# Nine masked products per block instead of ten, stores of dense tiles and edge sums issued from ScalarE, and ten columns fetched row by row instead of eight

## The chip, the core and the metric

One NeuronCore of a Trainium2 chip runs the whole program. The metric is device time in microseconds (us), as the median of three runs of the same kernel. TensorE is PE in the profile, VectorE is DVE, ScalarE is ACT, GpSimd is POOL and SyncE is SP. SP computes nothing here: it issues DMAs in program order, and a semaphore wait on SP holds up all that is written behind it.

## What is computed

A graph layer with 50,000 nodes of 64 features, 25,000 edges sorted by destination and 10 relation types, followed by a residual add and a layer norm of every node:

```python
proj = jnp.einsum('ni,rio->nro', nfeat, relation_weight)      # 10 matrices of 64 x 64
t_r, h_r = proj[src, etype], proj[dst, etype]
att = jnp.sum(t_r * jnp.tanh(h_r + efeat), axis=-1)
a = segment_softmax(att, dst)
h_nb = segment_sum(nfeat[src] * a[:, None], dst)
out = leaky_relu((nfeat + h_nb) @ res_fc_w.T) + leaky_relu((nfeat * h_nb) @ res_fc2_w.T)
x = layernorm(x + out)
```

Here segment_softmax is a softmax over the edges of one destination (in the source: segment_max, exp, segment_sum and a division).

## The kernel before, in words

The edges lie in 128 partitions of 196 consecutive columns, so one **column** is 128 edges, one per partition, and one **block** is eight columns (25 blocks, the last of four). The nodes lie in 49 **dense tiles** of 1,024 rows. A node without edges needs only the dense part; a node with edges is overwritten later by its edge result.

The program is one software pipeline of steps s = -1 to 28, written out by hand per engine. In step s the masked products of block s run, the softmax and running sums of block s-1, and the output part of block s-2, with up to three dense tiles between them (steps -1 to 15). Without dense tiles (from step 16 on) a step has less work.

**Relation types.** `turn_in(s)` transposes the gathered source and destination rows of block s into `xT_ps`. For each relation r, DVE's `mask(s, r)` (L962) makes a copy of them in which all columns of another type are zero: it compares `typ` (the types of the block, sent to all partitions) with r and multiplies. PE's `quad(s, r)` multiplies the copy with the matrix `w_rel[:, r]` and adds into `t_ps` and `h_ps`. There are ten masks and ten quads per block, in a ring of four copies `xm`. `mask(s, 0)` waits for `xT_done` and for `typ_in`, the landing of `typ`.

**SP's loop.** In step s SP issues in this order: `load_typ(s + 1)` (L342, 512 KB into `typ`, after all masks of step s-1), `load_e(s + 2)` (L356, L357, L359), and then, between each other, three loads of dense input `load_x` (L317), three stores of dense results `store_o` (L323, each waits for ACT's normalization of its tile), six chunks of `rows_at`, and last `store_hist(s - 1)` (L363), the running sums `es` of a block. `rows_at` (L389) fetches the destination rows of one column per row block, one row of 256 bytes per DMA: a **chunk** is one load of eight addresses from SBUF into registers (L386) and eight DMAs. A column is 16 chunks. The columns fetched so are the last ones of the blocks in `ROW_BLOCKS` (eight blocks); the chunks begin in step 1 and stand six to a step.

**POOL's list.** POOL issues all other gathers (L453, one indirect DMA per column and side: 384), then waits until every dense tile is stored (`o_stored`), then issues 196 scatters of edge results (L477, one per column, each block after `fmul_done`). After the scatter of block 20 it waits for all `hist` stores, gathers one row of `hist` per partition (`es_end`, L488), scatters the last four blocks, and ends with one scatter of `out_fix` (L494). `pace` adds waits on marks of PE's progress, so that POOL never runs too far ahead of it.

**ACT.** A step of ACT begins with `tanh`, then `dense_copy`, `heads`, `dense_norm` (L730), `dense_relu`, `weights` (L737) and so on. `final_out` writes `out_r` for the scatters.

Of the kernel before, what the change touches and what calls it, by code (L numbers as in the profile page):

```python
# [12 lines left out]
P = 128  # L13
DMA = 16
# [26 lines left out]
def gnn_resnorm(nc, x, src, dst, eattr, etype, relw, resw, resw2, out):  # L41
# [14 lines left out]
    def cols(s):  # L56
        return min(COLS, T - s * COLS)
# [15 lines left out]
    for s in range(-1, LAST + 1):  # L73
        for d in tiles(s)[0:1]:
            TR_DENSE[d], tr_uses = tr_uses, tr_uses + 1
        if 0 <= s - 2 < NS:
            for g in range(groups(s - 2)):
                TR_PAIR[s - 2, g], tr_uses = tr_uses, tr_uses + 1
        for d in tiles(s)[1:3]:
            TR_DENSE[d], tr_uses = tr_uses, tr_uses + 1  # L80
    LATE = (ND - 1) // 3 - 2
    ROW_BLOCKS = list(range(5, 25, 3)) + [24]
    CHUNK = 8
    PER_STEP = 6

# [11 lines left out]
    with ExitStack() as ctx:  # L97
# [44 lines left out]
        typ = sb("typ", [P, RT, COLS * P])  # L142
        xm = sb("xm", [P, RM, COLS * P])
        ea = sb("ea", [P, RE, COLS, D])
        es = sb("es", [P, RS, COLS, D])
# [47 lines left out]
        rows_in, ids_in = sems("rows_in", len(ROW_BLOCKS)), sem("ids_in")  # L193
        at_done = sem("at_done")
        typ_in = sems("typ_in", RT)
        e_in = sems("e_in", RE)
# [103 lines left out]
        def _(sp):  # L300
# [18 lines left out]

            def store_o(d):  # L320
                sp.wait_ge(dmul_done, d + 1)
                for a, b in x_parts(d):
                    sp.dma_start(out[d * DB + a * DR:d * DB + b * DR, :].rearrange("(p j) f -> p (j f)", j=DR), o_t[a:b, d % RO, :]  # L323
                                 ).then_inc(o_stored[d % RO], DMA)

            load_x(0)
# [10 lines left out]
            def load_typ(s):  # L337
                if not 0 <= s < NS:
                    return
                wait(sp, masked, (s - RT + 1) * R)  # L340
# [8 lines left out]
            def load_e(s):  # L349
# [11 lines left out]
            def store_hist(e):  # L361
                sp.wait_ge(chain_done, C_BEFORE[e + 1])
                sp.dma_start(hist.rearrange("(p c) f -> p c f", c=T)[:, e * COLS:e * COLS + cols(e), :],  # L363
                             es[:, e % RS, 0:cols(e), :]).then_inc(hist_stored[e % RS], DMA)

# [39 lines left out]
            for s in range(-1, LAST + 1):  # L405
                d = 3 * s + 3
                load_typ(s + 1 if s >= 0 else NS)
                load_e(s + 2 if s >= 0 else NS)
                rows_at((s - 1) * PER_STEP)
                for n in tiles(s - 2)[2:3]:  # L410
                    store_o(n)
                load_x(d + 4)
                rows_at((s - 1) * PER_STEP + 1)
                load_x(d + 5)
                rows_at((s - 1) * PER_STEP + 2)
                for n in tiles(s - 1)[0:2]:
                    store_o(n)
                rows_at((s - 1) * PER_STEP + 3)
                load_x(d + 6)
                rows_at((s - 1) * PER_STEP + 4)  # L420
                rows_at((s - 1) * PER_STEP + 5)
                if 0 <= s - 1 < NS:
                    store_hist(s - 1)

# [77 lines left out]
        def _(pe):  # L502
# [12 lines left out]
            def turn_in(s):  # L515
                pe.wait_ge(gathered[s % RX], sum(len(columns(n)) for n in range(s % RX, s + 1, RX)) * DMA)
                if s in ROW_BLOCKS:
                    pe.wait_ge(rows_in[ROW_BLOCKS.index(s)], P * DMA)
                wait(pe, masked, s * R)
# [27 lines left out]

            def quad(s, r):
                pe.wait_ge(masked, s * R + r + 1)
                if r == 0:  # L550
                    wait(pe, prod_done, s)
                b = (s * R + r) % RM
                n = cols(s) // 2 * P
                for h in range(2):
                    pe.matmul(t_ps[h * D:(h + 1) * D, 0:n], w_rel[0:D, r, :], xm[0:D, b, h * n:(h + 1) * n],  # L555
                              start=(r == 0), stop=(r == R - 1), skip_group_check=True)
                    mm = pe.matmul(h_ps[(1 - h) * D:(2 - h) * D, 0:n], w_rel[D:P, r, :], xm[D:P, b, (1 - h) * n:(2 - h) * n],  # L557
                                   start=False, stop=(r == R - 1), skip_group_check=True)
                mm.then_inc(quad_done, 1)
# [61 lines left out]
            pe.wait_ge(typeT_out, 2)  # L621
            pe.wait_ge(setup_m, 3)
            for s in range(-1, LAST + 1):
                main, e, f = 0 <= s < NS, s - 1, s - 2
# [44 lines left out]
                if s == NS:  # L669

                    pe.wait_ge(max_done, NS)
                    pe.wait_ge(masked, NS * R)
                    pe.matmul(xT_ps[:, 0:P], m_all[:, T:T + 1].to_broadcast([P, P]), ident[:, :],
                              start=True, stop=True).then_inc(fx_pe, 1)
# [25 lines left out]
        def _(act):  # L700

            def tanh(e):
# [22 lines left out]
            def dense_norm(d):  # L725
# [6 lines left out]
                ins.then_inc(dmul_done, 1)  # L732

            def weights(e):
# [58 lines left out]
            for s in range(-1, LAST + 1):  # L793
# [6 lines left out]
                if s == 0:  # L800
                    act.wait_ge(xT_done, 1)
                    act.copy(xfix[:, :], xsd[:, 0, 0, 1, :]).then_inc(xfix_done, 1)
                if D0 is not None:
                    dense_copy(D0)
# [28 lines left out]
                if quarters > 1 and f < LATE:  # L833
                    pair_out(f, 1)
                if D0 is not None:
                    dense_square(D0)
# [10 lines left out]
                if quarters > 3 and f < LATE:  # L847
                    pair_out(f, 3)
                if D1 is not None:
                    dense_square(D1)  # L850
# [23 lines left out]
        def _(v):  # L874
# [25 lines left out]
            for h in range(2):  # L900
                q = slice(h * D, (h + 1) * D)
                v.tensor_copy(bd_cat[q, 0, q], s_ps[q, 0:D]).then_inc(setup_w, 1)
                v.tensor_copy(bd_both[q, q], s_ps[q, D:2 * D]).then_inc(setup_w, 1)
            v.wait_ge(setup_w, 6)
            v.tensor_scalar(bd_relu[:, :], bd_both[:, :], 1.0 - SLOPE, None, ALU.mult).then_inc(setup_w, 1)
# [50 lines left out]
            def mask(s, r):  # L956
                n = cols(s) * P
                if r == 0:
                    v.wait_ge(xT_done, s + 1)
                    v.wait_ge(typ_in[s % RT], turn(s, RT) * DMA)  # L960
                wait(v, quad_done, s * R + r + 1 - RM)
                v.scalar_tensor_tensor(xm[:, (s * R + r) % RM, 0:n], typ[:, s % RT, 0:n], float(r), xT_ps[:, 0:n],  # L962
                                       ALU.is_equal, ALU.mult).then_inc(masked, 1)
# [145 lines left out]
            for s in range(-1, LAST + 1):  # L1109
# [26 lines left out]
                if main:  # L1136
                    mask(s, 4)
                if main:
                    mask(s, 5)
                if DP is not None:  # L1140
# [6 lines left out]
                if main:  # L1147
                    mask(s, 6)
                if on:
# [6 lines left out]
                if main:  # L1156
                    mask(s, 7)
                if on:
# [4 lines left out]
                if main:  # L1163
                    mask(s, 8)
                if D0 is not None:
# [6 lines left out]
                if main:  # L1172
                    mask(s, 9)
                if D1 is not None:
# [110 lines left out]
```

## Time and profile before

| | us |
|---|---|
| median of three runs | 757.95 (756.63 to 759.64) |
| the profiled execution, device time | 756.72 |
| its span, first to last instruction | 755.0 |

| engine | busy us | share of the span |
|---|---|---|
| DVE | 628.1 | 83% |
| POOL | 570.6 | 76% |
| PE | 570.4 | 76% |
| ACT | 484.4 | 64% |

SP has no busy time in this table, because issuing DMAs isn't counted as busy. What SP does is read from its timeline: each entry is the time at which it begins to issue, how long the issue takes, and how many DMAs of that line follow each other. POOL's small pauses named "issue" are time in which it waited for nothing that the profile shows.

### The profile page before, as it was taken

The numbers are of one execution on the slowest core, as the hardware profiler recorded it, in microseconds if no ns is written. First come the engines' busy times: TensorE is split into PE (matmuls) and PEld (weight loads), VectorE is DVE, ScalarE is ACT, GpSimd is POOL, SyncE is SP. The second block draws the span as 40 slices with busy tenths as digits, with TensorE's granted clock in tenths as the row PEclk, the third lists the DMA queues.
The fourth block names the chain that finished last, engine by engine and source line by source line (L and its number), as shares of the span: only waits on it lengthen the run. The fifth ranks groups of instructions, "written<-read, shape, count | busy, mean of one in ns | idle before, by whom it ended". The sixth has DMA issues, their size and how long they took to land. (4 is left out here: it accounts for less than half of the span.)

```text
span 755.0 us, 14910 instructions
## 1 busy us (share of the span) xinstructions
PE 570.4 (76%) x3948; PEld 312.4 (41%) x3948; DVE 628.1 (83%) x1118; ACT 484.4 (64%) x1432; POOL 570.6 (76%) x590
## 2 busy tenths in 40 slices
PE   1897888888888898888888887899988898853000
PEld 0652454454454454454454453444444444542000
DVE  2689899999999999999999999999998798862010
ACT  0376777778778788778778778755543545665040
POOL 6777777777777777777777777767777777777776
PEclk9999999999999999999999999999999999965555
DMA  5463434434434435434434424321222202100000
GB/s 124 102 193 85 123 99 138 116 107 137 124 100 138 125 96 139 124 97 139 137 84 138 121 56 123 96 72 36 76 75 75 76 28 88 42 32 17 19 18 16
DMA packets 49458, 70.44 MB, mean 93 GB/s; under 512 B 17450, under 2 KB 20966, under 8 KB 49374
## 3 DMA queue, kind: packets, MB, share of 16 engines
q1 hardware_dynamic: 30750, 52.33, 21.7%
q0 software_dynamic: 18624, 17.16, 11.0%
q8 instruction: 32, 0.52, 0.3%
q14 instruction: 52, 0.43, 0.2%
HBM read 45.61 MB, written 25.78 MB: 95 GB/s over the span
## 5 line engine op out<-in xcount | busy, mean ns | idle before, releaser
L453 POOL DMA_INDIRECT xsd<-in_x,ends_i x384 | 376.0, 979 | 117.9 <-issue 108.6
L555 PE MATMUL t_ps<-xm,w_rel 64*64 64x512 f32 (+1 forms) x1000 | 271.9, 627 | 41.7 <-DVE xm L962 40.8
L962 DVE SCALAR_TENSOR_TENSOR xm<-typ,xT_ps 128x1024 f32<-128x1024 f32 (+1 forms) x250 | 292.0, 1185 | 7.7 <-issue 7.7
L557 PE MATMUL h_ps<-xm,w_rel 64*64 64x512 f32 (+1 forms) x1000 | 271.7, 627 | 0.0
L477 POOL DMA_INDIRECT out<-out_r,row_i x196 | 191.5, 977 | 61.2 <-issue 57.3
L555 PEld LDWEIGHTS t_ps<-xm,w_rel 64*64 64x64 f32 x1000 | 53.6, 135 | 144.6 <-DVE xm L962 117.6
L572 PE MATMUL y_ps<-bd_cat,dT 128*128 128x256 f32 x392 | 97.2, 392 | 17.6 <-DVE zd L1024 14.7
L730 ACT ACTIVATE o_t<-zd,rstd 128x64 f32<-128x64 f32 x392 | 98.8, 337 | 14.7 <-DVE rstd L1046 14.6
L572 PEld LDWEIGHTS y_ps<-bd_cat,dT 128*128 128x128 f32 x392 | 72.0, 194 | 30.8 <-issue 12.9
L1004 DVE SCALAR_TENSOR_TENSOR es<-es,wd,wx 128x64 f32<-128x64 f32 x196 | 55.2, 282 | 11.3 <-DVE es L1004 0.5
L737 ACT ACTIVATE wd<-delta 128x16 f32<-128x16 f32 (+1 forms) x25 | 5.4, 216 | 88.5 <-DVE delta L992 88.5
L592 PEld LDWEIGHTS s_ps<-bd_both,uwT 128*128 128x128 f32 x224 | 30.0, 195 | 63.0 <-issue 50.8
L557 PEld LDWEIGHTS h_ps<-xm,w_rel 64*64 64x64 f32 x1000 | 53.7, 136 | 0.0
L582 PE MATMUL tr_ps<-ident,uw 128*128 128x128 f32 x196 | 33.9, 299 | 25.6 <-DVE uw L1056 10.0
L743 ACT ACTIVATE wx<-xsd,wd 128x64 f32<-128x64 f32 x196 | 52.1, 337 | 0.8
L592 PE MATMUL s_ps<-bd_both,uwT 128*128 128x128 f32 x224 | 40.3, 303 | 14.5 <-issue 14.5
L789 ACT ACTIVATE out_r<-zcf,rstd 128x64 f32<-128x64 f32 x196 | 49.1, 333 | 0.0
L582 PEld LDWEIGHTS tr_ps<-ident,uw 128*128 128x128 f32 x196 | 22.0, 148 | 64.7 <-issue 35.0
L782 ACT ACTIVATE sqf<-zcf 128x512 f32<-128x512 f32 (+1 forms) x25 | 15.3, 613 | 40.0 <-DVE zcf L1099 40.0
L1024 DVE TENSOR_TENSOR zd<-rd,y_ps 128x512 f32<-128x512 f32 x49 | 33.3, 679 | 9.2 <-ACT rd L716 9.2
L723 ACT ACTIVATE sqd<-zd 128x512 f32<-128x512 f32 x49 | 30.9, 630 | 12.6 <-DVE zd L1034 12.6
L776 ACT ACT_TABLE_LOAD x29 | 37.2, 1283 | 0.5
(155 smaller groups left out, 845.1 us busy)
## 6 DMA issues: line engine op xcount, KB each, us to landing
xsd<-in_x SPq DMA_DIRECT2D x1024, 0.2 KB
x_in<-in_x SPq DMA_DIRECT2D x48, 256.0 KB
typ<-typ_d SPq DMA_DIRECT2D x24, 512.0 KB
out<-o_t SPq DMA_DIRECT2D x48, 256.0 KB
xsd<-in_x,ends_i POOLq DMA_INDIRECT x384
hist<-es SPq DMA_DIRECT2D x24, 256.0 KB, 2.0
ea<-in_edge_attr SPq DMA_DIRECT2D x24, 224.0 KB
out<-out_r,row_i POOLq DMA_INDIRECT x196, 2.1
```

The source lines that it names most:

```text
L453: pool.indirect_dma_start(xsd[:, s % RX, j, side, :], None, x[:, :], bass.IndirectOffsetOnAxis(ap=ends_i[:, side, c:c + 1], axis=0),).then ...
L477: pool.indirect_dma_start(out[:, :], bass.IndirectOffsetOnAxis(ap=row_i[:, c:c + 1], axis=0), out_r[:, s % RW, j, :], None, bounds_check=t ...
L555: pe.matmul(t_ps[h * D:(h + 1) * D, 0:n], w_rel[0:D, r, :], xm[0:D, b, h * n:(h + 1) * n], start=(r == 0), stop=(r == R - 1), skip_group_c ...
L557: mm = pe.matmul(h_ps[(1 - h) * D:(2 - h) * D, 0:n], w_rel[D:P, r, :], xm[D:P, b, (1 - h) * n:(2 - h) * n], start=False, stop=(r == R - 1) ...
L572: mm = pe.matmul(y_ps[:, j * 2 * P:(j + 1) * 2 * P], dT[:, d % 2, j * P:(j + 1) * P], bd_cat.rearrange("p k f -> p (k f)"), start=True, st ...
L582: mm = pe.transpose(tr_ps[:, j * P:(j + 1) * P], uw[:, g * QUAD + j, :, :].rearrange("p k f -> p (k f)"), ident[:, :])
L592: mm = pe.matmul(s_ps[:, YQ + j * P:YQ + (j + 1) * P], uwT[:, q // 2, k * P:(k + 1) * P], bd_both[:, :], start=True, stop=True)
L730: ins = act.activation(o_t[:, d % RO, j * D:(j + 1) * D], zd[:, d % RZ, j * D:(j + 1) * D], ACT.Copy, scale=rstd[:, s % 2, d % 3, j:j + 1])
L743: ins = act.activation(wx[:, j, :], xsd[:, e % RX, j, 0, :], ACT.Copy, scale=wd[:, e % 2, 0, j:j + 1])
L789: ins = act.activation(out_r[:, f % RW, j, :], zcf[:, f % 2, j, :], ACT.Copy, scale=rstd[:, s % 2, 3, j:j + 1])
L962: v.scalar_tensor_tensor(xm[:, (s * R + r) % RM, 0:n], typ[:, s % RT, 0:n], float(r), xT_ps[:, 0:n], ALU.is_equal, ALU.mult).then_inc(mask ...
L1004: v.scalar_tensor_tensor(es[:, e % RS, j, :], old, wd[:, e % 2, 1, j:j + 1], wx[:, j, :], ALU.mult, ALU.add).then_inc(chain_done, 1)
```

## The change

Three things are changed together.

**Nine masks.** In the setup DVE subtracts the last relation's matrix from the nine others. In each block ACT copies the unmasked transposed rows to a new tile `xc` (`plain`), and PE multiplies `xc` with the last matrix; the nine masked products then add the differences. There are still ten quads per block; the plain one stands at place 4. `mask(s, 0)` now waits for `plain_done` in place of `xT_done`.

**Stores on ACT.** `store_o` and `store_hist` move from SP to ACT with their waits. `store_hist` now stands one step later.

**Ten columns row by row.** `ROW_BLOCKS` has ten blocks (5, 7, ... 23), and `PER_STEP` is eight chunks per step: 160 chunks in steps 1 to 20 in place of 128 in steps 1 to 22. POOL's list has 382 gathers.

```diff
+    RB = R - 1
+    PLAIN_AT = 4
-    ROW_BLOCKS = list(range(5, 25, 3)) + [24]
+    ROW_BLOCKS = list(range(5, 25, 2))
-    PER_STEP = 6
+    PER_STEP = 8
...
-                rows_at((s - 1) * PER_STEP)
-                for n in tiles(s - 2)[2:3]:
-                    store_o(n)
+                for n in range(3):
+                    rows_at((s - 1) * PER_STEP + n)
                 load_x(d + 4)
-                rows_at((s - 1) * PER_STEP + 1)
                 load_x(d + 5)
...
-                if 0 <= s - 1 < NS:
-                    store_hist(s - 1)
+                for n in range(6, PER_STEP):
+                    rows_at((s - 1) * PER_STEP + n)
...
+            def quad(s, at):
+                plain = at == PLAIN_AT
+                r = RB if plain else at - (at > PLAIN_AT)
+                if plain:
+                    pe.wait_ge(plain_done, s + 1)
+                else:
+                    pe.wait_ge(masked, s * RB + r + 1)
...
+            def plain(s):
+                n = cols(s) * P
+                act.wait_ge(xT_done, s + 1)
+                wait(act, quad_done, (s - 1) * R + PLAIN_AT + 1 if s > 0 else 0)
+                act.copy(xc[:, 0:n], xT_ps[:, 0:n]).then_inc(plain_done, 1)
...
+                for n in tiles(s - 2)[2:3]:
+                    store_o(n)
+                if 0 <= s - 2 < NS:
+                    store_hist(s - 2)
                 if 0 <= e < NS:
                     weights(e)
...
             def mask(s, r):
                 if r == 0:
-                    v.wait_ge(xT_done, s + 1)
+                    v.wait_ge(plain_done, s + 1)
```

SP, one pass of its loop with dense tiles, before. `row_ids` holds the addresses, `xsd` the fetched rows, `o_t` the dense results, `es` the running sums; "waits" names the semaphores:

```order
L342 DMA typ<-typ_d 128x1024 [waits masked]
L356 DMA ea<-in_edge_attr 112x512 [waits eadd_done]
...
L386 TENSOR_LOAD row_ids
L389 DMA xsd<-in_x 1x256 x8
L323 DMA out<-o_t 128x512 [waits dmul_done]
L317 DMA x_in<-in_x 128x512 [waits tr_in]
...
L323 DMA out<-o_t 128x512 [waits dmul_done] x2
L386 TENSOR_LOAD row_ids
L389 DMA xsd<-in_x 1x256 x8
```

And the same stretch now:

```order
L344 DMA typ<-typ_d 128x1024 [waits masked]
L358 DMA ea<-in_edge_attr 112x512 [waits eadd_done]
...
L383 TENSOR_LOAD row_ids
L386 DMA xsd<-in_x 1x256 x8
L325 DMA x_in<-in_x 128x512 [waits tr_in] x2
L383 TENSOR_LOAD row_ids
L386 DMA xsd<-in_x 1x256 x8
```

The stores and their waits are gone from the pass, and the pair TENSOR_LOAD and eight DMAs stands eight times in it, not six.

ACT at the start of a step with dense tiles, before (`g_t` is the tanh, `h_t` the `heads`, `wd` the softmax weights):

```order
L706 ACTIVATE g_t<-h_ps 128x512 [waits prod_done,quad_done]
L711 COPY dT<-tr_ps 128x512 [waits zadd_done,tr_in]
...
L716 ACTIVATE rd<-y_ps 128x512 [waits zadd_done,y_done]
L737 ACTIVATE wd<-delta 128x16 [waits den_done,delta_done]
```

And now:

```order
L704 ACTIVATE g_t<-h_ps 128x512 [waits prod_done,quad_done]
L710 COPY xc<-xT_ps 128x1024 [waits quad_done,xT_done]
L715 COPY dT<-tr_ps 128x512 [waits zadd_done,tr_in]
...
L720 ACTIVATE rd<-y_ps 128x512 [waits zadd_done,y_done]
L741 DMA out<-o_t 128x512 [waits dmul_done]
L746 DMA hist<-es 128x512 [waits chain_done]
L752 ACTIVATE wd<-delta 128x16 [waits den_done,delta_done]
```

The copy to `xc` stands between tanh and `dense_copy`, and the stores stand ahead of the softmax weights.

## Rows read from the trace of the kernel before

**Rows 1.** Page, costliest groups: line, engine, operation, count | busy, mean ns | idle before.

```profile
L453 POOL DMA_INDIRECT xsd<-in_x,ends_i x384 | 376.0, 979 | 117.9 <-issue 108.6
```

**Rows 2.** Timeline of POOL: start us, us, instruction, idle before and its releaser.

```profile
495.36 0.94 POOL L453 DMA_INDIRECT xsd<-in_x,ends_i  x1 [0.30 <-issue]
498.09 1.00 POOL L477 DMA_INDIRECT out<-out_r,row_i  x1 [1.79 <-DMA out<-o_t]
...
713.53 0.99 POOL L488 DMA_INDIRECT es_end<-hist,fix_i  x1 [0.31 <-issue]
...
750.59 0.97 POOL L494 DMA_INDIRECT out<-out_fix,fix_i  x1 [0.30 <-issue]
```

**Rows 3.** Timeline of SP, one pass without dense tiles.

```profile
599.05 0.43 SPq L342 DMA_DIRECT2D typ<-typ_d  x1
599.53 0.45 SPq L356 DMA_DIRECT2D ea<-in_edge_attr  x1
600.02 0.44 SPq L357 DMA_DIRECT2D ea<-in_edge_attr  x1
601.38 20.21 SPq L389 DMA_DIRECT2D xsd<-in_x  x48
621.64 0.36 SPq L363 DMA_DIRECT2D hist<-es  x1
622.06 0.42 SPq L342 DMA_DIRECT2D typ<-typ_d  x1
```

**Rows 4.** Timeline of PE, the same stretch.

```profile
598.90 1.09 PE L523 MATMUL xT_ps<-ident,xsd 128*128 128x128 f32 x8
...
605.16 1.04 PE L555 MATMUL t_ps<-xm,w_rel 64*64 64x512 f32 x1 [3.47 <-DVE xm L962]
```

**Rows 5.** Timeline of DVE, first masks of blocks 22 and 24.

```profile
603.88 2.35 DVE L962 SCALAR_TENSOR_TENSOR xm<-typ,xT_ps 128x1024 f32<-128x1024 f32 x2 [2.94 <-issue]
...
647.52 1.27 DVE L962 SCALAR_TENSOR_TENSOR xm<-typ,xT_ps 128x512 f32<-128x512 f32 x2
```

**Rows 6.** Timeline of SP, first row fetch, and passes with dense tiles.

```profile
53.35 3.10 SPq L389 DMA_DIRECT2D xsd<-in_x  x8
...
200.46 0.42 SPq L342 DMA_DIRECT2D typ<-typ_d  x1
...
203.05 2.55 SPq L389 DMA_DIRECT2D xsd<-in_x  x8
...
228.64 0.42 SPq L342 DMA_DIRECT2D typ<-typ_d  x1
...
444.20 9.92 SPq L389 DMA_DIRECT2D xsd<-in_x  x24
```

**Rows 7.** Timeline of DVE, first masks of blocks 16 and 17.

```profile
474.19 2.34 DVE L962 SCALAR_TENSOR_TENSOR xm<-typ,xT_ps 128x1024 f32<-128x1024 f32 x2
...
494.88 2.34 DVE L962 SCALAR_TENSOR_TENSOR xm<-typ,xT_ps 128x1024 f32<-128x1024 f32 x2
```

**Rows 8.** Windows: us; busy of PE, PEld, DVE, ACT, POOL; PE clock; DMA share; GB/s.

```profile
599.05:622.06 23.01, 19.06 (x143) 10.01 (x143) 19.13 (x34) 11.26 (x33) 17.52 (x19) 0.93 0.21 66
200.46:228.64 28.18, 23.74 (x165) 13.10 (x165) 27.57 (x47) 22.90 (x71) 21.48 (x23) 1.00 0.43 121
```

**Rows 9.** Waits: who waited for whom, us in total, times, longest.

```profile
ACT wd L737 <- DVE delta L992: 88.5, 24, 7.4
...
SPq L323 <- ACT o_t L730: 42.7, 18, 4.3
```

**Rows 10.** Timeline of ACT: a copy, last dense normalization, heads of the last block.

```profile
482.31 0.56 ACT L764 COPY uwT<-tr_ps 128x512 f32<-128x512 f32 x1
...
487.56 2.02 ACT L730 ACTIVATE o_t<-zd,rstd 128x64 f32<-128x64 f32 x8
...
676.04 1.03 ACT L755 ACTIVATE y_ps<-es,rs 128x64 f32<-128x64 f32 x4 [0.58 <-DVE zf L1082]
```

**Rows 11.** Page, DMA issues: line, size, us from issue to landing.

```profile
hist<-es SPq DMA_DIRECT2D x24, 256.0 KB, 2.0
```

More of the change, by code:

```diff
@@ L339, in load_typ @@
                     return
-                wait(sp, masked, (s - RT + 1) * R)
+                wait(sp, masked, (s - RT + 1) * RB)
                 n = cols(s) * P
@@ L518, in turn_in @@
                     pe.wait_ge(rows_in[ROW_BLOCKS.index(s)], P * DMA)
[L519 removed]
+                wait(pe, masked, s * RB)
                 half = cols(s) // 2
@@ L546, in add_edges @@
                 mm.then_inc(eadd_done, 1)
-            def quad(s, r):
-                pe.wait_ge(masked, s * R + r + 1)
-                if r == 0:
+            def quad(s, at):
[5 more added lines that the diff above has]
+                    pe.wait_ge(masked, s * RB + r + 1)
+                if at == 0:
                     wait(pe, prod_done, s)
-                b = (s * R + r) % RM
                 n = cols(s) // 2 * P
+                moving = xc[:, :] if plain else xm[:, (s * RB + r) % RM, :]
+                w = w_rel[:, r, :]
                 for h in range(2):
[L555 to L558, printed above, removed]
+                    pe.matmul(t_ps[h * D:(h + 1) * D, 0:n], w[0:D, :], moving[0:D, h * n:(h + 1) * n],
+                              start=(at == 0), stop=(at == R - 1), skip_group_check=True)
+                    mm = pe.matmul(h_ps[(1 - h) * D:(2 - h) * D, 0:n], w[D:P, :], moving[D:P, (1 - h) * n:(2 - h) * n],
+                                   start=False, stop=(at == R - 1), skip_group_check=True)
                 mm.then_inc(quad_done, 1)
@@ L732, in dense_norm, with store_o, store_hist @@
                 ins.then_inc(dmul_done, 1)
+            def store_o(d):
+                act.wait_ge(dmul_done, d + 1)
+                for a, b in x_parts(d):
+                    act.dma_start(out[d * DB + a * DR:d * DB + b * DR, :].rearrange("(p j) f -> p (j f)", j=DR), o_t[a:b, d % RO, :]
+                                 ).then_inc(o_stored[d % RO], DMA)
+            def store_hist(e):
+                act.wait_ge(chain_done, C_BEFORE[e + 1])
+                act.dma_start(hist.rearrange("(p c) f -> p c f", c=T)[:, e * COLS:e * COLS + cols(e), :],
+                             es[:, e % RS, 0:cols(e), :]).then_inc(hist_stored[e % RS], DMA)
             def weights(e):
@@ L802, in _ @@
                     act.copy(xfix[:, :], xsd[:, 0, 0, 1, :]).then_inc(xfix_done, 1)
+                if 0 <= s < NS:
+                    plain(s)
                 if D0 is not None:
@@ L834, in _ @@
                     pair_out(f, 1)
+                for n in done[0:1]:
+                    store_o(n)
                 if D0 is not None:
@@ L848, in _ @@
                     pair_out(f, 3)
+                for n in done[1:2]:
+                    store_o(n)
                 if D1 is not None:
@@ L958, in mask @@
                 if r == 0:
-                    v.wait_ge(xT_done, s + 1)
+                    v.wait_ge(plain_done, s + 1)
                     v.wait_ge(typ_in[s % RT], turn(s, RT) * DMA)
-                wait(v, quad_done, s * R + r + 1 - RM)
-                v.scalar_tensor_tensor(xm[:, (s * R + r) % RM, 0:n], typ[:, s % RT, 0:n], float(r), xT_ps[:, 0:n],
+                m = s * RB + r
+                wait(v, quad_done, quad_count(m - RM) if m >= RM else 0)
+                v.scalar_tensor_tensor(xm[:, m % RM, 0:n], typ[:, s % RT, 0:n], float(r), xT_ps[:, 0:n],
                                        ALU.is_equal, ALU.mult).then_inc(masked, 1)
@@ L1147, in _ @@
                 if main:
-                    mask(s, 6)
+                    mask(s, 5)
                 if on:
@@ L1156, in _ @@
                 if main:
-                    mask(s, 7)
+                    mask(s, 6)
                 if on:
@@ L1163, in _ @@
                 if main:
-                    mask(s, 8)
+                    mask(s, 7)
                 if D0 is not None:
@@ L1172, in _ @@
                 if main:
-                    mask(s, 9)
+                    mask(s, 8)
                 if D1 is not None:
```

28 lines of the change are left out of this document (10 added, 18 removed).

## The prediction, made before the changed kernel had run

> **What bounds the kernel now.** I read the page's costliest groups first, then POOL's timeline, then SP's, and then where DVE's first mask of a block stands against SP's issue of that block's `typ`.
>
> POOL bounds the kernel from end to end. One gather takes 0.98 us and 0.30 us of pause, 384 times [rows 1], and the scatters go on at the same pace. The reader is to see in POOL's timeline that its idle time is the usual 0.30 before each instruction, with one exception: the first scatter waits 1.79 us for the last dense store [rows 2]. So what removes work from DVE gives nothing by itself. What counts is POOL's own list, and whether the rest stays ahead of it.
>
> The rest stays ahead by little at one place, and that is SP. In the late steps one pass of SP's loop takes 23.01 us, from the issue of `typ` at 599.05 to that of the next at 622.06, and it is all issuing: three loads, 48 row fetches in 20.21 us, one store [rows 3]. The step itself would need less: blocks 16 and 17 start 20.69 us apart [rows 7]. So block 22 waits for SP: its transposes end at 599.99 [rows 4], but its first mask starts at 603.88 after 2.94 us of idle time [rows 5], 4.83 us after its `typ` was issued. I take 4.83 us as the time that `typ` needs from issue to use. In the dense steps SP has room: the steps are 28.2 us long, DVE is busy for 27.57 of them [rows 8], and SP even waits there for ACT, 42.7 us in 18 times [rows 9].
>
> **The change part by part.**
>
> *Two gathers fewer.* At the pitch of 1.25 us between plain gathers (0.94 and 0.30 [rows 2]) POOL saves 2.5 us. If the dense store came early enough, the wait of 1.79 would shrink to the usual 0.30, for 1.5 us more: 4.0 us in all.
>
> *Nine masks.* One mask is 1.17 us (half of 2.34 [rows 7]). DVE is full, so a dense step can shrink from 28.2 to about 27.0 us, and a late one from 20.7 to about 19.5. ACT's copy of 128x1024 has no row. A copy of half its elements takes 0.56 us [rows 10], so I estimate 1.1 us, and bound it by 0.6 and 2.0. In a dense step ACT has room, since it waits 88.5 us in 24 blocks for `delta` [rows 9], and DVE has four other instructions between tanh and the first mask. In a late step it has two, and the first mask now stands behind transposes, copy and semaphore, which can give back up to 1.2 us. I take 20.0 us for a late step, between 19.5 and 20.7.
>
> *Stores on ACT.* Four issues per step leave SP, of 0.4 us each or less (the one of `hist` takes 0.36 [rows 3]), and the same come to ACT, ahead of the softmax weights. An issue on ACT has no row; I take SP's, with bounds of nothing and twice that. ACT's waits cover it in dense steps. The waits for ACT that SP loses were slack, not work: they give SP nothing that it lacks.
>
> *Eight chunks per step.* This is the term that decides. In 20.21 us stand six groups of eight fetches of 2.55 us [rows 3, 6] and five pauses between them (a load of addresses into registers each): (20.21 - 15.30) / 5 = 0.98 us. A chunk costs SP 3.5 us, whatever else happens. With dense tiles three chunks take 9.92 us [rows 6], so a pause there is 1.13; I take 1.0, and bound it by 0.85 and 1.15. Two more chunks add 7.0 us to a pass.
>
> - A late pass becomes 23.01 - 0.42 (the store of `hist` and its gap) + 7.0 = 29.6 us.
> - A dense pass: 2.6 us from `typ` to the first fetch (200.46 to 203.05 [rows 6]); eight chunks of 2.55 with seven pauses of about 1.0, 27.4 us; three input loads with their gaps, 1.2 us. Sum 31.2 us, against a dense step of 27.0.
>
> So SP becomes the slowest part of every step from 1 to 20. Its first pass with rows starts fetching at 53.35 now [rows 6]; I keep this, since it loses two stores ahead of it and gets two more lists of addresses and a short wait for a dense tile within the pass. Then:
>
> - pass 1 ends at 53.35 + 28.6 = 82;
> - passes 2 to 13, with dense loads: 12 x 31.2 = 374.4, to 456.4;
> - passes 14 to 20, without: 7 x 29.6 = 207.2, to 663.6. Here `typ` of block 22 is issued, which was at 599.05 [rows 3].
>
> SP issues `typ` almost a step before it is used at first, loses some 4 us of this lead per step, and holds up compute from about block 8 on. Block 22 starts at 663.6 + 4.83 = 668.4, not at 603.88. Two late steps of 20.0 bring block 24 to 708.4 (647.52 before [rows 5]).
>
> *What is late next.* The gather of `es_end` must wait for all stores of `hist`. The last one now stands on ACT behind the heads of block 24, which end at 677.07 [rows 10], 29.6 us after that block's first mask. One mask of a half block (0.6 us) goes, 0.3 us for the issue and 2.0 us to landing come [rows 11]: 708.4 + 29.0 + 2.3 = 739.7. It starts at 713.53 now [rows 2]. From there POOL needs 38.0 us to the end of its last scatter (713.53 to 751.56 [rows 2]), and nothing else is later: the two chains that feed the last scatters take less. So the last scatter ends at 777.7, the span at 3.4 us more (755.0 against 751.56), 781.1, and the device time 1.7 us above that (756.72 against 755.0): 782.8. The profiled execution lies 1.2 us below the median of the runs, so the median should be about **784**.
>
> An independent stop on the way: the last dense tile is normalized 15.4 us after block 16's first mask (489.58 [rows 10] against 474.19 [rows 7]). That mask comes at 82 + 374.4 + 29.6 + 4.8 = 490.8, so the tile is ready at about 505 with one mask less, and stored at 508.5. POOL, done with its gathers at about 494, must wait some 14 us there.
>
> *A rule that speaks the other way.* In the late pass the DMA engines are busy for 0.21 of the time and in a dense one for 0.43 [rows 8], while SP issues without a pause. The Trainium skill, "DMA: Bandwidth & Descriptors", section "Issuing engines are not separate DMA queues", says that issuing from several engines saves only the sequencer's time to start a DMA, and that this is usually small beside the DMA itself. By that rule the added fetches would be as good as free and the first rival would hold. The rows here speak against "usually small" for rows of 256 bytes: their start alone fills SP.
>
> **The rivals.**
>
> - *SP keeps up, and POOL remains the bound.* The mechanism: SP's pass fits into the step. For this a pass must be 27.0 us or less, so a chunk 2.97 us or less, which is a pause of 0.4 us where the rows show 0.98 and 1.13. For it speaks only that SP waits in dense steps now. Then POOL gives 756.72 - 4.0 = 752.7, or 754.2 if the dense store still holds it: 754 to 755.5 on the median, not slower.
> - *The delay reaches the dense store alone.* If late passes were 27.3 us or less, `hist` would be stored before POOL comes to `es_end`. Then only the wait before the scatters counts: they start at 508.5 and not at 498.09, so 756.72 + 10.4 = 767.1, 768 on the median. Against it: late passes with 48 fetches already take 23.0.
> - *It gets worse than the sum.* If each pause were 1.15 us, twenty passes would grow by 1.2 us or more, 24 us in all: 808. In the same direction goes TensorE's clock: after 3.47 us of idle time its matmuls take 1.04 us [rows 4], and at block 22 the granted clock of the stretch is 0.93 [rows 8]. In the late steps PE would now idle for 9 us per block. SP's pass hides most of it; where it doesn't, in blocks 22 to 24, it costs some 2 us each, 6 us.
>
> **How the numbers follow.** The forecast, SP's pass as the bound with `es_end` late: 0.76, around 784. The dense store alone: 0.08, at 768. Worse than the sum: 0.09, up to 808. SP keeps up: 0.07, at 754 to 755.5; a difference of 0.5% (3.8 us) is about what a measurement of this kernel can tell from no change, so this case is divided into 0.04 faster and 0.03 same. Slower: 0.93. The bounds of the pause over twenty passes (some 10 us each way for values that are likely together), of `typ` and of a late step give 770 to 800 for the forecast alone. Downwards I go to 768, to take in the second rival; upwards to 802.
>
> **What would show it right or wrong.** In the profile of the changed kernel SP's passes should be about 31 us with dense tiles and 29 to 30 without, with no wait of SP for ACT; from about block 8 on the first mask should start 4 to 5 us after SP's issue of its `typ`, with idle time on DVE ahead of it. POOL should wait some 14 us before its first scatter for `o_t`, and again for semaphores of ACT or PE in the scatters of the last blocks. `es_end` should be gathered near 740. The forecast is wrong if DVE shows no such idle time, or if passes of SP are under 28 us.

## The result, and the profile after

The changed kernel takes **789.21 us** on the median of eight runs (787.60 to 791.46), the kernel before 757.80 in the same comparison: a ratio of 1.0415, with a 95% interval of 1.0399 to 1.0431. It is slower by 31 us. The forecast was 784.0, in a range of 768 to 802. The profiled execution took 789.83 us, with a span of 788.1.

From the page of the changed kernel, lines on POOL's gathers and DVE's masks, then DMA issues (the last number is us from issue to landing):

```profile
L444 POOL DMA_INDIRECT xsd<-in_x,ends_i x382 | 377.3, 988 | 129.6 <-issue 106.5
L990 DVE SCALAR_TENSOR_TENSOR xm<-typ,xT_ps 128x1024 f32<-128x1024 f32 (+1 forms) x225 | 264.4, 1185 | 77.6 <-issue 56.7
...
typ<-typ_d SPq DMA_DIRECT2D x24, 512.0 KB, 4.5
...
hist<-es ACTq DMA_DIRECT2D x24, 256.0 KB, 3.1
```

POOL's gathers answer to [rows 1]: two fewer, and yet 377.3 us in place of 376.0. The masks have 77.6 us of idle time ahead of them; on the page of the kernel before they have 7.7:

```profile
L962 DVE SCALAR_TENSOR_TENSOR xm<-typ,xT_ps 128x1024 f32<-128x1024 f32 (+1 forms) x250 | 292.0, 1185 | 7.7 <-issue 7.7
```

Where this stands is read from SP's timeline, one pass with dense tiles and one without (start us, us, instruction, DMAs in a row), against [rows 3, 6]:

```profile
246.13 9.82 SPq L386 DMA_DIRECT2D xsd<-in_x  x24
256.00 0.84 SPq L325 DMA_DIRECT2D x_in<-in_x  x2
257.69 9.49 SPq L386 DMA_DIRECT2D xsd<-in_x  x24
267.23 0.36 SPq L325 DMA_DIRECT2D x_in<-in_x  x1
268.44 6.25 SPq L386 DMA_DIRECT2D xsd<-in_x  x16
274.75 0.35 SPq L344 DMA_DIRECT2D typ<-typ_d  x1
...
610.51 0.36 SPq L344 DMA_DIRECT2D typ<-typ_d  x1
...
612.72 27.26 SPq L386 DMA_DIRECT2D xsd<-in_x  x64
640.02 0.36 SPq L344 DMA_DIRECT2D typ<-typ_d  x1
```

SP issues without a break. The late pass from 610.51 to 640.02 is 29.5 us, and 27.26 of it are 64 fetches and the seven loads of addresses between them. DVE's timeline shows the first mask of the block whose `typ` was issued at 640.02:

```profile
644.45 2.35 DVE L990 SCALAR_TENSOR_TENSOR xm<-typ,xT_ps 128x1024 f32<-128x1024 f32 x2 [8.65 <-issue]
```

It comes 4.43 us after the issue, and DVE has stood idle for 8.65 us. Every block from 9 to 22 starts like this, 3.7 to 5.4 us after its `typ` was issued, with DVE idle ahead of it. POOL's waits (who waited for whom, us in total, times, longest) and its timeline, against [rows 2]:

```profile
POOL xsd L444 <- PE h_ps L554: 17.0, 24, 7.1
POOL out L468 <- PE h_ps L554: 11.7, 11, 5.9
POOL out L468 <- ACT out_r L804: 7.3, 2, 4.0
POOL out L468 <- DMA out<-o_t: 6.5, 1, 6.5
```

```profile
508.32 0.94 POOL L444 DMA_INDIRECT xsd<-in_x,ends_i  x1 [0.30 <-issue]
515.79 1.00 POOL L468 DMA_INDIRECT out<-out_r,row_i  x1 [6.54 <-DMA out<-o_t]
...
648.02 0.99 POOL L468 DMA_INDIRECT out<-out_r,row_i  x1 [3.02 <-PE h_ps L554]
...
746.60 0.99 POOL L479 DMA_INDIRECT es_end<-hist,fix_i  x1 [0.52 <-DMA hist<-es]
...
782.42 0.97 POOL L468 DMA_INDIRECT out<-out_r,row_i  x1 [0.30 <-issue]
783.69 0.97 POOL L485 DMA_INDIRECT out<-out_fix,fix_i  x1 [0.30 <-issue]
```

POOL, which hardly ever waited before, now waits at several places for work that is late: in its gathers for PE's marks, at the first scatter for the last dense tile, and among the scatters for marks and for `out_r`. Each of these waits contains the usual pause of 0.30 us. Without it the four lines are 9.8, 8.4, 6.7 and 6.2 us, 31 us in all, which is nearly the whole of the 33 us by which the span grew. At `es_end` POOL waits for `hist`, but only 0.2 us beyond the pause. The waits are spread over the whole program, so the kernel is not held up at one point; everything runs at the speed of SP's loop.

The windows of pass 1's end to pass 13's, and on to pass 20's (the issues of `typ` for blocks 3, 15 and 22), with busy times and granted clock, against [rows 8]:

```profile
84.10:462.62 378.52, 318.19 (x2111) 176.30 (x2107) 341.90 (x587) 300.31 (x883) 287.55 (x290) 0.95 0.40 113
462.62:670.04 207.42, 143.02 (x1004) 71.79 (x1003) 136.56 (x240) 100.46 (x293) 144.03 (x148) 0.83 0.20 62
```

Twelve dense passes take 31.5 us each and seven late ones 29.6, and the busiest engine is so for 341.9 of 378.5 us there (DVE) and for 144.0 of 207.4 here (POOL).

### The profile page after: what moved, and what is told of

The parts are those of the page before. It is cut to its first block and busy times, and to the rows that moved or that the text cites. A ratio compares the mean times of both kernels' runs of the same rounds, so it can differ in the third digit from the quotient of the medians.

```text
span 788.1 us, 15483 instructions
## 1 busy us (share of the span) xinstructions
PE 585.3 (74%) x3948; PEld 321.6 (41%) x3948; DVE 604.5 (77%) x1094; ACT 508.0 (64%) x1457; POOL 572.0 (73%) x588
## 5 line engine op out<-in xcount | busy, mean ns | idle before, releaser
L444 POOL DMA_INDIRECT xsd<-in_x,ends_i x382 | 377.3, 988 | 129.6 <-issue 106.5
L552 PE MATMUL t_ps<-xm,w_rel 64*64 64x512 f32 (+1 forms) x900 | 258.9, 673 | 88.2 <-DVE xm L990 87.6
L990 DVE SCALAR_TENSOR_TENSOR xm<-typ,xT_ps 128x1024 f32<-128x1024 f32 (+1 forms) x225 | 264.4, 1185 | 77.6 <-issue 56.7
L554 PE MATMUL h_ps<-xm,w_rel 64*64 64x512 f32 (+1 forms) x900 | 258.9, 673 | 0.0
L552 PEld LDWEIGHTS t_ps<-xm,w_rel 64*64 64x64 f32 x900 | 55.7, 147 | 190.8 <-DVE xm L990 142.2
L569 PE MATMUL y_ps<-bd_cat,dT 128*128 128x256 f32 x392 | 100.9, 403 | 17.6 <-DVE zd L1052 14.7
L569 PEld LDWEIGHTS y_ps<-bd_cat,dT 128*128 128x128 f32 x392 | 73.9, 198 | 31.7 <-issue 12.6
L554 PEld LDWEIGHTS h_ps<-xm,w_rel 64*64 64x64 f32 x900 | 55.7, 147 | 0.0
L704 ACT ACTIVATE g_t<-h_ps 128x512 f32<-128x512 f32 (+1 forms) x25 | 14.8, 590 | 39.0 <-PE h_ps L554 38.6
```

The costliest lines, as they stand in the source:

```text
L444: pool.indirect_dma_start(xsd[:, s % RX, j, side, :], None, x[:, :], bass.IndirectOffsetOnAxis(ap=ends_i[:, side, c:c + 1], axis=0),).then ...
L552: pe.matmul(t_ps[h * D:(h + 1) * D, 0:n], w[0:D, :], moving[0:D, h * n:(h + 1) * n], start=(at == 0), stop=(at == R - 1), skip_group_check ...
L554: mm = pe.matmul(h_ps[(1 - h) * D:(2 - h) * D, 0:n], w[D:P, :], moving[D:P, (1 - h) * n:(2 - h) * n], start=False, stop=(at == R - 1), ski ...
L569: mm = pe.matmul(y_ps[:, j * 2 * P:(j + 1) * 2 * P], dT[:, d % 2, j * P:(j + 1) * P], bd_cat.rearrange("p k f -> p (k f)"), start=True, st ...
L990: v.scalar_tensor_tensor(xm[:, m % RM, 0:n], typ[:, s % RT, 0:n], float(r), xT_ps[:, 0:n], ALU.is_equal, ALU.mult).then_inc(masked, 1)
```

## The experiments

The theory to test: SP's pass is the bound, through `typ`, and the row fetches alone are the cause. The rivals are the other two parts of the change.

### The ten columns undone

```diff
-    ROW_BLOCKS = list(range(5, 25, 2))
+    ROW_BLOCKS = list(range(5, 25, 3)) + [24]
-    PER_STEP = 8
+    PER_STEP = 6
```

> The changed kernel with the row fetch of before: eight columns, six chunks per pass; nine masks and the stores on ACT stay. Theory (two more chunks per pass make SP the bound): SP's passes shrink from 31.5 to about 24.5 us with dense tiles and from 29.6 to about 22.6 without, no first mask waits more than 2 to 3 us for typ, POOL is the bound again, and the time is that of the kernel before or up to 1.5 us less: 755 to 758. Rival (ACT's copy, the wait of the first mask for it, or the stores on ACT cost the time): 780 or more.

Measured: 759.59 us, ratio 1.0035 (1.0023 to 1.0047). With the masks and the stores as changed, but the old columns, all but some 2.7 us of the 31 (by the ratios) are gone. The masks hardly wait any more, as the line of the page shows:

```profile
L990 DVE SCALAR_TENSOR_TENSOR xm<-typ,xT_ps 128x1024 f32<-128x1024 f32 (+1 forms) x225 | 264.0, 1183 | 0.9
```

The time ends 1.6 us above what was expected. POOL's 196 scatters take 193.9 us there and 191.5 before: ten of them take over 1.03 us in place of five, and seven of the ten run beside DVE's `zcf<-zs,zf`. The same thing in POOL's gathers is taken up below.

### The ten columns alone

```diff
-    ROW_BLOCKS = list(range(5, 25, 3)) + [24]
+    ROW_BLOCKS = list(range(5, 25, 2))
-    PER_STEP = 6
+    PER_STEP = 8
...
                 rows_at((s - 1) * PER_STEP + 5)
+                rows_at((s - 1) * PER_STEP + 6)
+                rows_at((s - 1) * PER_STEP + 7)
```

> The kernel before with the ten columns and eight chunks per pass alone; ten masks, stores on SP. Theory: SP's pass is the old work of some 26 us plus 7.0, so 33 us with dense tiles, and 30 without; typ of block 22 is issued near 692, and the time is 800 to 806, more than the changed kernel's 789, since four stores per pass stay on SP. Rival (masks or ACT cost the time): 752 to 758.

Measured: 835.31 us, ratio 1.1025 (1.1004 to 1.1047). The direction is right, the size is off by some 30 us. SP's timeline, two passes around the last dense tile:

```profile
534.18 0.38 SPq L323 DMA_DIRECT2D out<-o_t  x1
...
541.70 0.85 SPq L323 DMA_DIRECT2D out<-o_t  x2
...
561.22 0.42 SPq L342 DMA_DIRECT2D typ<-typ_d  x1
...
573.65 0.73 SPq L323 DMA_DIRECT2D out<-o_t  x2
```

And POOL's:

```profile
545.56 0.94 POOL L455 DMA_INDIRECT xsd<-in_x,ends_i  x1 [0.30 <-issue]
576.88 1.00 POOL L479 DMA_INDIRECT out<-out_r,row_i  x1 [30.38 <-DMA out<-o_t]
```

ACT has normalized the last tile by 549.91, but its store stands in SP's next pass, behind `typ` and 24 fetches, and is issued at 573.65. POOL waits 30.38 us for it, and from then on issues almost without a wait to the end. On the way passes took 33.5 us, since the stores of 0.4 us each stand in them. So with SP as the bound the other two parts of the change, and by these rows the stores above all, are worth 46 us (835.31 against 789.21; no run separates the two here), while SP with six chunks had room for the stores.

### Nine masks alone

The kernel before with `xc`, `plain` and nine masks; stores and columns as before.

```diff
-                    v.wait_ge(xT_done, s + 1)
+                    v.wait_ge(plain_done, s + 1)
```

> The kernel before with nine masks and the plain product alone; eight columns, stores on SP. Theory (POOL is the bound and DVE has no say): 756 to 759, with steps of about 27 us in place of 28.2 in the dense stretch. Rival (the copy on ACT and the new wait cost): 5 us or more above the kernel before. Rival (DVE was the bound): 735 or less.

Measured: 756.98 us, ratio 0.9991 (0.9975 to 1.0006): no change, as expected, because POOL is the bound. But the dense steps did not become 27.0 us long. They are so for blocks 4 and 5, and 28.1 to 28.6 from block 6 on. DVE's waits, of this run:

```profile
DVE prod L995 <- ACT g_t L721: 20.4, 21, 2.2
DVE zd L1050 <- ACT rd L737: 12.4, 13, 7.0
```

In the kernel before, the same two waits are 8.9 us in 13 times and 9.2 in 3. In these steps the time of the tenth mask has become waits of DVE for ACT, which got the copy of 1.01 us.

### The stores alone

The kernel before with `store_o` and `store_hist` on ACT at their new places.

```diff
-                sp.dma_start(hist.rearrange("(p c) f -> p c f", c=T)[:, e * COLS:e * COLS + cols(e), :],
+                act.dma_start(hist.rearrange("(p c) f -> p c f", c=T)[:, e * COLS:e * COLS + cols(e), :],
```

> The kernel before with the stores of dense tiles and edge sums issued from ACT alone; ten masks, eight columns, six chunks. Theory: SP loses waits that were slack, ACT has room for four issues per step, POOL stays the bound; the last dense store comes early enough that the first scatter waits 0.3 us in place of 1.8: 755 to 758. Rival (issues on ACT hold up the softmax weights and with them the step): 760 or more, since in the kernel with old rows and both other parts the time was 759.6.

Measured: 763.83 us, ratio 1.0078 (1.0051 to 1.0105). Here the theory missed: by themselves the stores cost 6 us. POOL's 384 gathers take 382.4 us in place of 376.0 [rows 1], and the first scatter starts at 502.98 without a wait, not at 498.09 [rows 2]. POOL's timeline shows where:

```profile
228.92 0.94 POOL L436 DMA_INDIRECT xsd<-in_x,ends_i  x1 [0.30 <-issue]
230.17 1.47 POOL L436 DMA_INDIRECT xsd<-in_x,ends_i  x1 [0.30 <-issue]
231.95 0.94 POOL L436 DMA_INDIRECT xsd<-in_x,ends_i  x1 [0.30 <-issue]
```

And what DVE does at that time:

```profile
229.54 0.68 DVE L1057 TENSOR_TENSOR uw<-h_t,xsd 128x512 f32<-128x512 f32 x1
230.14 0.69 DVE L1058 TENSOR_TENSOR uw<-h_t,xsd 128x512 f32<-128x512 f32 x1
230.74 0.68 DVE L1036 SCALAR_TENSOR_TENSOR zd<-zsd,zd 128x512 f32<-128x512 f32 x1
```

From block 3 on one gather in every dense step takes 1.4 to 2.1 us at this place, and a second one 1.4 to 1.8 where DVE works on `l` and writes `zf` from it. In the kernel before this is there as well, but mostly shorter: 1.2 to 1.5 us, and mostly 1.1 at the second place. In the step shown the gather ends at 231.64, 0.22 us after `zd`. The last three runs follow this up.

### `typ` one step earlier

The changed kernel, with three buffers for `typ` in place of two (and 16 rows of `out_r` in place of 18 for room), so that `typ` is issued a step ahead.

```diff
-                load_typ(s + 1 if s >= 0 else NS)
+                load_typ(s + 2 if s >= 0 else NS)
```

> The changed kernel with typ loaded one block earlier: three buffers for typ, and load_typ(s + 2) in pass s; SP's passes keep all their row fetches and their length (out_r has 16 buffers in place of 18 for room in SBUF, which no wait notices). Theory (a block waits for its typ at the head of a late pass): up to block 14 the dense input loads, which stand behind the row fetches, hold the same pace of 31.4 us; from block 15 on compute runs ahead by up to one pass, block 22 starts near 644 in place of 674 and block 24 near 695 in place of 716, so es_end is gathered near 726: 765 to 774. Rival (compute waits for the fetched rows themselves, or for ACT, and typ only happens to come then): 785 or more.

Measured: 770.79 us, ratio 1.0176 (1.0138 to 1.0215). DVE's timeline, first mask of block 22:

```profile
640.78 2.35 DVE L991 SCALAR_TENSOR_TENSOR xm<-typ,xT_ps 128x1024 f32<-128x1024 f32 x2 [5.44 <-issue]
```

It comes at 640.78 and not at 674.36, that of block 24 at 693.94, and `es_end` at 724.62, close to the 644, 695 and 726 that were expected. So `typ` is the wire through which SP's pass reaches the late steps. In the dense ones it is not the only one: with `typ` issued some 31 us ahead, blocks 11 to 15 still start 30.6 to 31.6 us apart, and PE waits there for the dense input `x_in` (6.1 us in 4 times between 340 and 460), which stands behind the fetches in SP's pass, as was expected. What stays over the time before is the same pass, met later: blocks 19 to 23 again start 4.0 to 4.4 us after their `typ` was issued.

### Chunks of 4, 16 and 32 rows

The changed kernel with other chunks; the number of fetches per step stays at 64. With 32, `ROW_BLOCKS` also gets block 24, so that eleven columns are fetched.

```diff
-    CHUNK = 8
-    PER_STEP = 8
+    CHUNK = 16
+    PER_STEP = 4
```

> The changed kernel with chunks of four rows, 16 per pass: the same fetches, twice the loads of addresses. Theory (0.98 us per load): a pass grows by 8 x 0.98 = 7.8 us, to 39.3 us with dense tiles and 37.4 without; twenty passes bring some 150 us: 925 to 950. Rival (the fetches or their transfers set the pass, not the loads): 789 to 800.

> The changed kernel with chunks of 16 rows, four per pass: the same 1280 fetches on SP, but half as many loads of addresses into registers. Theory (a pause of 0.98 us per load, 0.32 us per fetch): a pass loses 4 x 0.98 = 3.9 us, so 27.6 us with dense tiles and 25.7 without; the steps of 27.3 us hardly wait, es_end is no longer late, and POOL is the bound: 752 to 756. Rival (the count of fetched rows, or their transfers, sets the time, not the loads of addresses): 785 or more. Rival (ACT's stores or copy): 785 or more.

> The changed kernel with chunks of 32 rows, two per pass, and eleven columns (block 24 too): 64 fetches per pass as in the changed kernel, a quarter of the loads of addresses. Theory: a pass loses 6 x 0.98 = 5.9 us against 31.5 and 29.6, so 25.6 us with dense tiles and 23.7 without, less than a dense step; POOL issues three gathers fewer than the kernel before and is the bound: 752 to 756, below the kernel with chunks of 16. Rival (64 fetches per pass are too many whatever the chunks): 765 or more.

Measured: 855.32 us with 4 (one run; 925 to 950 had been expected), **755.96** with 16 (ratio 0.9972, 0.9957 to 0.9987), and **756.01** with 32 (0.9961, 0.9944 to 0.9979). The last two are faster than the kernel before, by 0.3 to 0.4%. SP's late pass with 4, with 16 and with 32, one line of each kernel's timeline:

```profile
606.39 30.56 SPq L386 DMA_DIRECT2D xsd<-in_x  x64
```

```profile
611.60 24.99 SPq L386 DMA_DIRECT2D xsd<-in_x  x64
```

```profile
622.47 23.22 SPq L386 DMA_DIRECT2D xsd<-in_x  x64
```

At 0.319 us per fetch (2.55 for eight [rows 6]) 64 fetches are 20.4 us. What is left are 15, 7, 3 and 1 pauses with 4, 8, 16 and 32 rows: 0.68, 0.98, 1.53 and 2.8 us each. The pause is not fixed. These figures also contain whatever single fetches took longer, but the trace has the loads themselves (shortest, median and longest, in ns), of the kernels with 4, 8, 16 and 32:

```profile
L383 SPq TENSOR_LOAD <-row_ids x320: 461/557/1597, 50.0 to 733.6; - x160
L383 SPq TENSOR_LOAD <-row_ids x160: 697/784/1697, 49.9 to 665.8; - x160
L383 SPq TENSOR_LOAD <-row_ids x80: 1152/1233/2891, 51.8 to 630.2; - x80
L383 SPq TENSOR_LOAD <-row_ids x44: 2046/2124/3481, 52.5 to 659.7; - x44
```

The medians lie on a line: 0.33 us and 0.056 more for every address that is loaded. With a fixed pause 4 rows would have been far slower than they are, and 16 and 32 shorter in the pass than they are. Their late passes are 27.7 and 26.9 us, where 25.7 and 23.7 had been expected, and the first masks of the late blocks still wait for `typ` (DVE is idle for 6 to 8 us ahead of those of blocks 17 to 22 with 16 rows). The times of the two came out as expected all the same, since POOL hardly waits for anything there: it is the bound again.

### What lengthens POOL's gathers

Two runs change only the form of four DVE instructions, those that write `uw` and `zf`, to SCALAR_TENSOR_TENSOR with a factor of 1.0: one on the run with the stores alone, one on that with chunks of 16.

```diff
-                v.tensor_tensor(uw[:, 0:n, 0, :], h[:, 0:n, :], xd, ALU.add)
+                v.scalar_tensor_tensor(uw[:, 0:n, 0, :], h[:, 0:n, :], 1.0, xd, ALU.mult, ALU.add)
```

> The run with the stores alone on ACT, and besides four DVE instructions of each block's output part (two that write uw, two that write zf) in another form: SCALAR_TENSOR_TENSOR with a factor of 1.0 in place of TENSOR_TENSOR, with the same operands and results. In that run the gathers of POOL that are in flight at these places take 1.1 to 2.1 us, the others 0.945; in all 382.4 us for 384. Theory, that the form TENSOR_TENSOR with two SBUF operands holds POOL back: the long gathers go, their mean falls from 0.996 to about 0.95 us (some 365 us in all), POOL's list ends near 484 in place of 502, and the first scatter waits for the last dense store, issued at 493.9 there, so it starts at about 496.5 in place of 502.98: 757 to 758 us on the median in place of 763.8. Rival 1, that any DVE instruction with two SBUF operands does so: the mean stays within 0.985 to 1.0 and the time at 762 to 765. Rival 2, that the stores on ACT themselves lengthen the gathers: as rival 1.

> The changed kernel with chunks of 16 rows, and the same four DVE instructions as SCALAR_TENSOR_TENSOR. Theory, that their old form holds POOL back: the mean of the gathers falls from 0.983 to about 0.95 us, and the first scatter, which started at 496.43 without any wait, starts when the last dense tile is stored, 492.5 to 493.5, with a wait for o_t ahead of it. Further on the scatters meet the output part, which had already held POOL for 1.8 us (out_r) and 0.5 (hist), so not all of the 3 to 4 us comes through: 752 to 755 us, against 755.96 with the old form and 757.8 before. Rival, that the form changes nothing: a mean of 0.98 and 755 to 757 us.

Measured: 762.56 us (ratio 1.0061, 1.0038 to 1.0085) and 756.35 (0.9975, 0.9960 to 0.9990), with means of 988 and 984 ns of a gather, where the old form had 996 and 983. The theory fell: the form is not what matters. (`l`, which also has both operands in SBUF, had that other form from the start.) The third run takes one operand away, from `l` too:

```diff
+            def two(out, a, b, op, f):
+                if f >= LATE:
+                    return v.tensor_tensor(out, a, b, op)
+                return v.tensor_scalar(out, a, SLOPE, None, op)
...
-                v.tensor_tensor(uw[:, 0:n, 0, :], h[:, 0:n, :], xd, ALU.add)
+                two(uw[:, 0:n, 0, :], h[:, 0:n, :], xd, ALU.add, f)
```

> The run with the stores alone on ACT, and five DVE instructions of each block's output part (two that write uw, one l, two zf) changed to TENSOR_SCALAR with one operand from SBUF in place of two, in the blocks up to 13; the sum and the product with the neighbour's row, the maximum and the additions are left out there, so the output is not the reference's. The number of elements and of instructions stays. Theory, that a DVE instruction with two operands from SBUF holds POOL back when a gather meets it: the gathers at these places take 0.945 us as elsewhere, their mean falls from 0.996 to about 0.95 (some 365 us for 384 in place of 382.4), POOL ends its gathers near 484 to 486, and the first scatter waits for the last dense store and starts at about 496.5 in place of 502.98: 757 to 758 us in place of 763.8. If the instructions also get shorter, the dense store comes earlier, and the time goes to 755 or less. Rival, that the number of operands doesn't matter, only that DVE works on SBUF at the moment: gathers of 1.1 to 2.1 us remain, a mean of 0.985 to 1.0, and 761 to 765 us.

Measured: 750.26 us, ratio 0.9854 (0.9821 to 0.9887). From the groups of POOL's instructions, by line and shape:

```profile
L436 POOL DMA_INDIRECT xsd<-in_x,ends_i x384 | 368.0, 958 | 119.4 <-issue 107.9 <-PE h_ps L540 5.5 <-PE y_ps L555 2.5
```

From POOL's timeline of this run:

```profile
227.48 1.09 POOL L436 DMA_INDIRECT xsd<-in_x,ends_i  x1 [0.30 <-issue]
...
490.14 1.00 POOL L460 DMA_INDIRECT out<-out_r,row_i  x1 [0.30 <-issue]
```

Against the run with the stores alone the gathers shrink by 14.4 us in all, the first scatter comes 12.8 us earlier, and the span falls from 762.0 to 748.7. So these DVE instructions do lengthen POOL's gathers, and through them the kernel. They also got shorter (0.43 to 0.48 us on the mean in place of 0.68, and 0.79 in place of 1.2 for `l`), and a gather that meets them still takes 1.02 to 1.10 us. Whether it is the second operand or the time that counts, this run can't tell apart; the counts at the end of this document speak for the operand. Why the stores on ACT make it worse was not tried either; what the trace shows is that the dense steps are 28.4 us there and 28.2 before, with 21 or 22 gathers to a step in both, so that the same gather meets the same instruction step after step.

## Why the prediction was right

The forecast's mechanism held: SP's pass is the bound, through the fetches, and it reaches the late steps through `typ`. In the dense steps the loads of dense input are a second wire, which the prediction did not name. The time came out 5.2 us above the forecast on the median, and 7.0 on the profiled execution. The profiled execution was expected 1.2 us below the median and lies 0.6 above it; by this chance the median shows 1.8 us less of the miss. By the prediction's own steps:

- **A chunk costs SP 3.5 us.** Held: the late pass is 29.6 us, as forecast, and without a wait for ACT. The pause of 0.98 us was read rightly for eight addresses, and 0.78 of it is the load itself. That it depends on the load's size was not in the prediction and would have been needed for any other chunk.
- **Pass 1 ends at 82.** It ended at 84.10: 2.1 us. Its fetches began at 50.74 already, and not at 53.35, but SP then waited inside the pass, where 4.12 us went into two dense loads.
- **A dense pass is 31.2 us.** Seven of the twelve took 30.7 to 31.3 us, the one shown above 31.13 (243.62 to 274.75), so the usual pass was sized rightly. The other five took 31.8 to 32.7, the mean is 31.5, and the twelve give 4.1 us. This is the largest miss in the sum. In four of the five single instructions of SP took long: a load of addresses 1.4 to 1.7 us in three, a dense load 1.5 in one. Why is open.
- **4.83 us from the issue of `typ` to its use.** It was 4.32 at block 22, so that block came 6.0 us late against the forecast (674.36).
- **Nine masks: a late step of 20.0 us.** This step failed. Blocks 22, 23 and 24 are 20.88 and 20.67 us apart, as before the change (1.5 us in the sum), and in the run with the masks alone the dense steps went back to 28.1. The prediction had seen that the copy stands in the way of the first mask; what it missed is that DVE's freed time turns into waits for ACT: in these two steps DVE waits 3.1 us for the tanh, and 1.0 in two late steps before (494.88 to 536.20).
- **`hist` is late next, `es_end` at 739.7.** It was gathered at 746.60, after 0.52 us of waiting for `hist`: 30.69 us behind block 24's first mask, where 31.3 were reckoned. The tail held: 38.1 us to the end of the last scatter, that of `out_fix`, and 3.4 behind it. But `hist` was not late alone. 0.30 of the 0.52 us is the usual pause, so POOL came to `es_end` only 0.2 us before `hist` had landed, since its scatters had themselves waited for marks and `out_r`. The prediction expected waits in the last scatters, but took nothing on that path to be as late as `hist`; that the sum over `hist` alone fits so well is in part luck.
- **POOL is done with its gathers at 494 and waits some 14 us for the last dense tile.** This step failed. POOL's own gathers were already held by PE's marks, 9.8 us beyond the usual pauses, and got some 3 us longer themselves. They ended at 509.26, so only 6.54 us were left to wait. The stop itself also came later: the first scatter started at 515.79 and not at 508.5, and 6.4 us of that stand in block 16's first mask (497.25 in place of 490.8).
- **Two gathers fewer, 2.5 us.** No run shows this term alone. The ratio of 0.9972 with chunks of 16 is 2.1 us, and that of 0.9961 with 32, where three gathers (3.7 us at a pitch of 1.25) are saved, is 3.0, which is of the size that was reckoned. But both kernels also have the new masks and stores, and with these and the old columns the time was 2.7 us above the kernel before.

The rivals: that SP keeps up fell with SP's passes; with chunks of 16 POOL is the bound again, though SP's late pass of 27.7 us is still longer than the step. The dense store alone would have needed late passes of 27.3 us. PE's granted clock is lower, 0.83 in the late passes against 0.93 [rows 8], but the passes have the length that SP's issues give them, and the last two steps, 20.88 and 20.67 us, are as long as the late ones with the old columns (20.87 us at a granted clock of 1.00), so nothing here shows that it cost time. The rule of the Trainium skill that stood against the forecast ("DMA: Bandwidth & Descriptors", section "Issuing engines are not separate DMA queues", the start of a DMA is usually small) doesn't hold for these fetches: 64 of them with their addresses fill 27.26 us of SP.

## What to carry to other kernels

A queue that computes nothing can still be the bound: add up what it issues in one pass of its loop, with the loads of addresses, and compare the pass with the step before putting more on it. When such a queue falls behind, everything behind it in program order comes late by a pass, so what others wait for (here `typ` and the stores of dense tiles) should stand ahead of the bulk, or on another queue. And a change that costs time through one constant may be saved by that constant: the same ten columns with 16 addresses per load are slightly faster than the kernel before (0.3%).

## What the runs showed of the hardware that was not expected

- **A load of addresses into registers costs by its size**: 0.33 us and 0.056 us per address, from the medians of 0.557, 0.784, 1.233 and 2.124 us above.
- **POOL's gathers and DVE's work on SBUF get in each other's way.** A gather of 0.94 us takes 1.1 to 2.1 us when it meets the instructions that write `uw`, `l` and `zf`. In nine profiled executions (the two kernels, and those with the columns undone, the masks alone, the stores alone, chunks of 16 and 32, and the two with the other form), counted from 90 us on, 115 of the 117 gathers that began while `uw` was being written from SBUF took over 1.02 us, and 115 of the 130 that began during `l<-l`, but none of the 1,145 that began during a mask, which reads one operand from PSUM (`xT_ps`). The nearest comparison is `zd<-rd,y_ps`: it is a TENSOR_TENSOR of the size and time of `uw` (0.68 us), with `y_ps` in PSUM, and none of 243 gathers that began during it was lengthened; nor was any of 488 during reductions, which read one operand from SBUF. The Trainium skill, "SBUF — State Buffer", section "🔬 SBUF: two separate sides", says that DVE and GpSimd share a pair of ports as an exclusive lock, which a DVE instruction with two inputs from SBUF can hold against a GpSimd instruction that reads SBUF, and that the other then blocks. The gathers read their addresses `ends_i` from SBUF. These counts, the two forms that gave nearly the same gathers, and the gain with one operand agree with that. That not every instruction with two such operands lengthens a gather (41 of 110 that began during `zd<-zsd,zd`, 8 of 67 during `zcf<-zs,zf`, and none of 206 during the short `es<-es,wd,wx`) is left open.
- **A DMA issued by ACT** keeps it for 0.34 to 0.44 us in the median, about as long as SP (0.36). `hist` then landed after 3.1 us in place of 2.0 [rows 11], but after 2.5 with chunks of 16, so this is not due to the queue alone.
